# Chunk order in HBM for the own batch, the x1 scratch and the output: one 1 MB transfer per chunk in place of four of 2 KB pieces

**Profile.** How to read it: one execution, slowest core, us unless ns; L and a number is a source line. 1 busy time by engine, 2 the same in 40 slices (tenths; PEclk the granted TensorE clock), 3 DMA queues, 4 the chain that set the end, 5 groups by cost and what they waited for, 6 DMA issues and landing times.

```text
span 1307.3 us, 15876 instructions; the slowest of 8 cores (1294.1 to 1307.3 us)
## 1 busy us (share of the span) xinstructions
PE 888.3 (68%) x6567; PEld 311.4 (24%) x6567; DVE 836.5 (64%) x485; ACT 781.4 (60%) x909; POOL 56.6 (4%) x90
## 2 busy tenths in 40 slices
PE   5667566776766666767767666467878887799800
PEld 0111111111111111111111111134545556444300
DVE  2665877676776667767776678856767753477500
ACT  4777687777776777777777778356768773000000
POOL 1000000000000000000000000123330000000000
PEclk9999955555555655555555656688988899999955
DMA  9999999999999999999999994899999326999999
GB/s 292 335 344 335 345 342 337 340 345 333 343 341 338 342 340 338 343 336 343 335 342 344 336 341 152 220 239 259 288 256 251 90 83 186 195 240 249 274 291 261
DMA packets 92327, 380.60 MB, mean 291 GB/s; under 512 B 11264, under 2 KB 12512, under 8 KB 59232
## 3 DMA queue, kind: packets, MB, share of 16 engines
q1 hardware_dynamic: 67680, 327.07, 79.0%
q10 hardware_dynamic: 18432, 33.56, 9.2%
q0 software_dynamic: 6144, 18.95, 5.2%
HBM read 327.12 MB, written 52.43 MB: 290 GB/s over the span
## 4 chain that ended last, share of the span: by engine, by line
DMA 46%; SPq 19%; PE 16%; ACT 9%; issue 2%; DVE 1%; ACTq 0%; DVEq 0%
DMA ring<-in_x 43%; SPq L278 11%; SPq L267 9%; ACT area L377 6%; PE ps L961 5%; PE ps L802 3%; PE ps L756 2%; DMA out<-ring 2%; DMA ring<-x_scratch 1%; PE ps L815 1%; ACT area L361 1%; PE ps L834 1%; PE ps L776 1%; ACT area L373 1%; PE ps L946 1%
## 5 line engine op out<-in xcount | busy, mean ns | idle before, releaser
L522 DVE TENSOR_REDUCE x<-area 128x1 f32<-128x4096 f32 x126 | 556.7, 4420 | 240.3 <-ACT area L377 240.3
L756 PE MATMUL ps<-ring,negm_s 128*32 128x512 f32 x2048 | 479.0, 1029 | 148.6 <-DMA ring<-in_x 147.8
L377 ACT ACTIVATE area<-ring,x 128x4096 f32<-128x4096 f32 x126 | 467.3, 3708 | 11.6 <-DVE x L522 7.3
L776 PE MATMUL ps<-partial_sums,mean_s 128*128 128x1 f32 x256 | 72.0, 350 | 116.9 <-ACT area L361 116.1
L361 ACT ACTIVATE area<-ps 128x512 f32<-128x512 f32 x128 | 76.2, 595 | 124.2 <-PE ps L756 124.2
L776 PEld LDWEIGHTS ps<-partial_sums,mean_s 128*128 128x128 f32 x256 | 61.1, 297 | 334.9 <-ACT area L361 334.9
L756 PEld LDWEIGHTS ps<-ring,negm_s 128*32 128x32 f32 x2048 | 54.1, 139 | 362.7 <-DMA ring<-in_x 312.1
L640 DVE SCALAR_TENSOR_TENSOR ring<-ps,sc,ring 128x1024 f32<-128x1024 f32 x64 | 81.1, 1282 | 66.4 <-PE ps L802 65.5
L802 PE MATMUL ps<-area,weights_q 128*32 128x512 bf16 x1533 | 107.1, 416 | 10.6 <-DVE ring L640 4.9
L961 PE MATMUL ps<-area,rows_buf 128*128 128x512 f32 x256 | 110.3, 592 | 2.1 <-issue 1.3
L733 DVE TENSOR_TENSOR ring<-ps,ring 128x1024 f32<-128x1024 f32 x50 | 61.1, 1224 | 34.4 <-PE ps L961 25.7
(11 more groups left out here) (137 smaller groups left out, 370.1 us busy)
## 6 DMA issues: line engine op xcount, KB each, us to landing
ring<-in_x SPq DMA_DIRECT2D x256, 1024.0 KB, 33.4
ring<-in_x SPq DMA_DIRECT2D x128, 256.0 KB, 16.8
out<-ring ACTq DMA_DIRECT2D x100, 256.0 KB, 8.8
x_scratch<-ring POOLq DMA_DIRECT2D x72, 256.0 KB, 11.0
ring<-x_scratch SPq DMA_DIRECT2D x44, 256.0 KB, 14.9
area<-x_scratch SPq DMA_DIRECT2D x28, 256.0 KB, 8.7
out<-area ACTq DMA_DIRECT2D x28, 256.0 KB, 7.4
area<-in_rt SPq DMA_DIRECT2D x1, 4096.0 KB, 15.5
```

What stands on the lines that cost most here:

```text
L377: act.activation(squares_buf[:, n % 2], gslot(n % NGS), ACT.Square, bias=st(1, n), accum_out=st(2, n)).then_inc(squares_done, 1)
L522: nc.vector.tensor_reduce(st(3, n), squares_buf[:, n % 2], AXX, ALU.max).then_inc(largest_square_done, 1)
L756: last = mm(bank(n % 4)[32 * g:32 * g + 32, :], negm_s[:], gslot(n % NGS)[:, j * HW:(j + 1) * HW], start=(j < 4), stop=(j >= 4))
L776: mm(bank(4 + n % 4)[:, 0:1], mean_s[:], partial_sums[:, n:n + 1], start=True, stop=True).then_inc(group_mean_done, 1)
```

**Starting point.**

| | us |
|---|---|
| timed runs, median (lowest, highest) | 1333.05 (1324.99, 1335.62) |
| profiled execution, span of the slowest core (core 6) | 1307.3 |
| span of the fastest core | 1294.1 |
| TensorE matmul busy | 888.3 |
| VectorE busy | 836.5 |
| ScalarE busy | 781.4 |
| GpSimd busy | 56.6 |

**Reference program.**

```python
def _gn(v, G=16, eps=1e-5):
    B_, C_, H_, W_ = v.shape
    g = v.reshape(B_, G, C_ // G, H_, W_)
    m = jnp.mean(g, axis=(2, 3, 4), keepdims=True)
    s = jnp.var(g, axis=(2, 3, 4), keepdims=True)
    return ((g - m) / jnp.sqrt(s + eps)).reshape(v.shape)

# layer 0: quantised 3x3 convolution; q(t) = clip(round(t * 127 / max|t|), -127, 127),
# with the maximum over ALL of _gn(x), every batch
x = x + conv3x3(q(_gn(x)), q(weight)) * (sx * sw / 127**2) + bias
# layer 1: 2-D spectral convolution that keeps 32 x 16 modes
xf = jnp.fft.rfft2(_gn(x), norm='ortho')
y = jnp.einsum('ijab,ejab->eiab', R, xf[:, :, ix, :16])
x = x + irfft2(zeros.at[:, :, ix, :16].set(y), norm='ortho')
```

**Modification.** The host cuts every batch into chunks in the order in which a chunk lies in SBUF and hands the own one over as a further input, `xo`, of the shape [32, 128, 2048]. The scratch `x1` and the output have the same shape, and the host puts the output back in order. Each chunk is then one piece of 1 MB in HBM, 8 KB for each partition, and is moved by one transfer: 32 loads in place of 128, 18 stores to scratch in place of 72, 18 reloads in place of 72, 32 output stores in place of 128. The semaphore counts go from 64 to 16. `in_x`, the first stage and all compute instructions stay. Line numbers shift by 3 up to 13.

```diff
-    x1 = nc.dram_tensor("x1_scratch", [1, C, HW, HW], F32, kind="Internal").ap()
+    x1 = nc.dram_tensor("x1_scratch", [T, 128, FC], F32, kind="Internal").ap()
 
     x_chan = x.rearrange("b c (p j) w -> (b c) p (j w)", j=NJ)
-    x_rows = x[OWN:OWN + 1].rearrange("b c (n g r) w -> b n r c g w", g=4, r=4)
-    x1_rows = x1.rearrange("b c (n g r) w -> b n r c g w", g=4, r=4)
-    out_rows = out.rearrange("b c (n g r) w -> b n r c g w", g=4, r=4)
...
             def load(t):
-                for r in range(4):
-                    sp.dma_start(xslot(t % XS)[32 * r:32 * r + 32, :].rearrange("p (g w) -> p g w", g=4),
-                                 x_rows[0, t, r]).then_inc(chunk_landed[t % XS], 16)
+                sp.dma_start(xslot(t % XS), xo[t]).then_inc(chunk_landed[t % XS], 16)
...
-                sp.wait_ge(chunk_stored[(t - 1) % XS], ((t - 1) // XS + 1) * 64)
+                sp.wait_ge(chunk_stored[(t - 1) % XS], ((t - 1) // XS + 1) * 16)
...
-                    sp.wait_ge(out_stored[n % PL], n // PL * 64)
-                for r in range(4):
-                    sp.dma_start(place(n)[32 * r:32 * r + 32, :].rearrange("p (g w) -> p g w", g=4),
-                                 x1_rows[0, order(n), r]).then_inc(x1_landed[n % PL], 16)
+                    sp.wait_ge(out_stored[n % PL], n // PL * 16)
+                sp.dma_start(place(n), x1[order(n)]).then_inc(x1_landed[n % PL], 16)
...
                 pool.wait_ge(x1_half_done, 2 * t + 2)
-                for r in range(4):
-                    pool.dma_start(x1_rows[0, t, r],
-                                   xslot(t % XS)[32 * r:32 * r + 32, :].rearrange("p (g w) -> p g w", g=4)
-                                   ).then_inc(chunk_stored[t % XS], 16)
+                pool.dma_start(x1[t], xslot(t % XS)).then_inc(chunk_stored[t % XS], 16)
...
                 act.wait_ge(out_done, 2 * n + 2)
-                for r in range(4):
-                    act.dma_start(out_rows[0, order(n), r],
-                                  place(n)[32 * r:32 * r + 32, :].rearrange("p (g w) -> p g w", g=4)
-                                  ).then_inc(out_stored[n % PL], 16)
+                act.dma_start(out[order(n)], place(n)).then_inc(out_stored[n % PL], 16)
...
+    chunks = x.reshape(NB, C, HW // 16, 4, 4, HW).transpose(0, 2, 4, 1, 3, 5).reshape(NB, HW // 16, 128, NJ * HW)
+    arrays = dict(x=x, xo=chunks[0], wt=np.asarray(L0_conv_weight).transpose(1, 2, 3, 0),
...
-    out = nc.dram_tensor("out", [1] + list(x.shape[1:]), F32, kind="ExternalOutput").ap()
+    out = nc.dram_tensor("out", [HW // 16, 128, NJ * HW], F32, kind="ExternalOutput").ap()
```

More of the change, by code:

```diff
@@ L35, with build @@
 NK = 2 * NS
-def build(nc, x, wt, bias, rt, eh, ew, gh, ei, ident, mean, gsel, bsel, comb, gsum, gbc, pavg, negm, out):
+def build(nc, x, xo, wt, bias, rt, eh, ew, gh, ei, ident, mean, gsel, bsel, comb, gsum, gbc, pavg, negm, out):
     NB = x.shape[0]
@@ L302, in _ @@
             for kk in range(min(XS, KEPT)):
-                sp.wait_ge(chunk_stored[kk], len(range(kk, KEPT, XS)) * 64)
+                sp.wait_ge(chunk_stored[kk], len(range(kk, KEPT, XS)) * 16)
             for n in range(XS, T):
@@ L311, in _ @@
                 if n >= PL:
-                    sp.wait_ge(out_stored[n % PL], n // PL * 64)
-                for r in range(4):
-                    sp.dma_start(place(n)[32 * r:32 * r + 32, :].rearrange("p (g w) -> p g w", g=4),
-                                 x1_rows[0, order(n), r]).then_inc(x1_landed[n % PL], 16)
+                    sp.wait_ge(out_stored[n % PL], n // PL * 16)
+                sp.dma_start(place(n), x1[order(n)]).then_inc(x1_landed[n % PL], 16)
             for n in range(T - PL, T):
-                sp.wait_ge(out_stored[n % PL], (n // PL + 1) * 64)
+                sp.wait_ge(out_stored[n % PL], (n // PL + 1) * 16)
         @block.gpsimd
@@ L390, in scaled @@
             def scaled(t):
-                act.wait_ge(chunk_landed[t % XS], (t // XS + 1) * 64)
+                act.wait_ge(chunk_landed[t % XS], (t // XS + 1) * 16)
                 if t >= 2:
@@ L613, in quantise @@
                 g0 = 4 * (t % 4)
-                dve.wait_ge(chunk_landed[t % XS], (t // XS + 1) * 64)
+                dve.wait_ge(chunk_landed[t % XS], (t // XS + 1) * 16)
                 nc.vector.tensor_scalar(scaled_buf[:, t % 2, HF:2 * HF], xslot(t % XS)[:, HF:2 * HF], qtab[:, 0:1],
@@ L728, in _ @@
                 if n >= XS:
-                    dve.wait_ge(x1_landed[n % PL], (n // PL + (1 if n % PL >= XS else 0)) * 64)
+                    dve.wait_ge(x1_landed[n % PL], (n // PL + (1 if n % PL >= XS else 0)) * 16)
                 for h in range(2):
@@ L1018 @@
     R = R.transpose(0, 1, 3, 4, 5, 2).reshape(128, KM * KM * C)
-    arrays = dict(x=x, wt=np.asarray(L0_conv_weight).transpose(1, 2, 3, 0),
+    chunks = x.reshape(NB, C, HW // 16, 4, 4, HW).transpose(0, 2, 4, 1, 3, 5).reshape(NB, HW // 16, 128, NJ * HW)
+    arrays = dict(x=x, xo=chunks[0], wt=np.asarray(L0_conv_weight).transpose(1, 2, 3, 0),
                   bias=np.asarray(L0_conv_bias).reshape(C, 1), rt=R, **constants(NB))
@@ L1024 @@
         aps[name] = nc.dram_tensor(f"in_{name}", list(a.shape), F32, kind="ExternalInput").ap()
-    out = nc.dram_tensor("out", [1] + list(x.shape[1:]), F32, kind="ExternalOutput").ap()
+    out = nc.dram_tensor("out", [HW // 16, 128, NJ * HW], F32, kind="ExternalOutput").ap()
     build(nc, **aps, out=out)
-    feeds = [dict(shared, in_x=np.roll(x, -(c + 1), axis=0)) for c in range(NB)]
+    feeds = [dict(shared, in_x=np.roll(x, -(c + 1), axis=0), in_xo=np.ascontiguousarray(chunks[c]))
+             for c in range(NB)]
     r = run_bass_kernel_spmd(nc, feeds, core_ids=list(range(NB)))
-    return np.concatenate([r.results[c]["out"] for c in range(NB)])
+    outs = np.stack([r.results[c]["out"] for c in range(NB)]).reshape(NB, HW // 16, 4, C, 4, HW)
+    return np.ascontiguousarray(outs.transpose(0, 3, 1, 4, 2, 5)).reshape(NB, C, HW, HW)
```

**Outcome.** The kernel now needs 7.9% less time.

| | before | changed |
|---|---|---|
| timed runs, median | 1329.02 us (4 runs) | 1225.74 us (4 runs, 1224.78 to 1235.63) |
| ratio to before | | 0.921, 95% interval 0.917 to 0.925 |
| profiled execution, slowest core's span | 1307.3 us | 1224.7 us |
| its device time | not given | 1226.45 us |

The change made the kernel faster by 7.9%, some 105 us; the two medians themselves differ by 103.3. The forecast was 1243 us with a range of 1224 to 1288: the result lies in the range, but at its fast end, by rival D's 1229 and outside the 1233 to 1260 of the likeliest case.

A forecast was written before the change was run, and what follows sets the result against it. The prediction took full DMA engines at low rates to bound the kernel after 800 us. Gains of 57 us in the convolution stage and 33 in the output stage made 90, so 1333 - 90 = 1243 us, range 1224 to 1288.

The forecast's parts named there:

- rival D: Both stages: mixed traffic at 355 GB/s or so, convolution bound by compute alone, time 1229 us; chance 0.10.
- the likeliest case: Whole kernel: mixed traffic at 305 to 345 GB/s, time 1233 to 1260 us; chance 0.62.
- The second sign: Convolution stage: combine halves in the changed profile should run from 838 to about 1010 us.
- Issues count for nothing: DMA issue on SP and GpSimd: fewer issues save about 2.5 us per chunk on SP, hidden by transfers, counted at nothing.
- The rate is the whole of the change: Stages after 800 us: the whole gain comes from a higher DMA rate, strided reads at 231 GB/s seeming the slow part.
- Mixed traffic at 325 GB/s: Convolution and output stages: loads and stores together at 325 GB/s, bounds 267 and 340; output stage gains 33 us.
- The convolution stage is then bound by compute at 5.39 us a chunk: Convolution stage: chunks without load waits take 5.39 us; 62.6 us less 3 and 2.3 gives a 57 us gain.
- No change between the stages: Last combine to first output add: nobody waits for chunk transfers there, so no gain was counted.
- 25.8 us around the span: Outside the profiled span: the 25.8 us between span and timed median carry over unchanged.
- A: Convolution and output stages: only reads gain, mixed traffic at about 280 GB/s, time 1285 us; chance 0.20.
- B: After 800 us: the mix of cores and stages limits the rate, nothing gains, time 1333 us; chance 0.05.
- C: Stores: contiguous ones could be slower than strided ones; at 180 GB/s the time is 1369 us; chance 0.03.

The follow-up runs named there:

- split4: Changed kernel with chunk order in HBM kept, but four transfers of 32 partitions per chunk again: 1240.94 us, ratio 0.945 to the kernel before.
- columns4: Changed kernel with four transfers per chunk, each a quarter row of all 128 partitions: 1261.77 us, ratio 0.949 to the kernel before.
- piece2k: Changed kernel with one transfer per chunk, but chunks cut into 2 KB pieces 256 B apart: 1222.34 us, ratio 0.930 to the kernel before.
- pitch: Changed kernel with 8 KB pieces, channels 1 MB apart in HBM, four transfers per chunk: 1349.43 us, ratio 1.028 to the kernel before.
- padded: Kernel before with 4 KB of padding behind each channel of own batch, scratch and output: 1302.07 us, ratio 0.978.
- again: Kernel before once more, without an edit: median 1318.66 us, ratio 1.004; profiled execution 1314.95 us at a span of 1313.1.
- after2: Changed kernel once more, without an edit, on another chip: 1226.20 us, ratio 0.920 to the kernel before.
- undo_out: Changed kernel with the output stores alone back in the old layout, four transfers per chunk: 1255.88 us.

**Why the prediction held, and where it did not.**

*DMA sets the time of both stages, and compute would be the bound of the first only when loads are in time.* Held. The waits of `scaled` went from 60.9 us to none; the forecast said below 10. The second sign that it named did not come out: the combine halves take 183.3 us from first to last, where it had 838 to about 1010, 172.

*Issues count for nothing.* Not shown as stated. An issue on ScalarE's queue takes 0.34 us at the median against 1.05, as its queue has room, but the number of transfers could not be parted from their shape: split4 and columns4 both have four, and split4 loses 1.5% against piece2k on its own chip, columns4 3% against the changed kernel by ratio.

*The rate is the whole of the change, and it is low because the reads are strided.* The first half held, the second failed. Reads alone are at 220 to 234 GB/s in any layout as long as a transfer covers 32 partitions (before, pitch, padded, split4), and at 305 to 323 when it covers 128 (the first stage's 333 to 338 is of that kind too). So the copies of rows far apart in HBM, which the prediction took for kin of these 231 GB/s, don't account for them: with 4 KB of padding it is 234, in a contiguous chunk 228. The comparison of 231 with the first stage's 338 changed width, length and place together, and I read only the last two. The layout does matter, but where loads meet stores: 326 against 254 to 267 with 2 KB pieces 1 MB apart and 215 with 8 KB pieces.

*Mixed traffic at 325 GB/s.* 323 in the convolution stage, as taken, and 344 in the output stage from 1130 to 1180 us; stores alone run at 365, above the 340 that I had as the upper bound. This is the mis-sized term of the output stage: the 43 transfers took 136.1 us where 142.8 were forecast, a gain of 39.4 in place of 33.

*The convolution stage is then bound by compute at 5.39 us a chunk.* The place was right, the size was off: 5.97 us while the DMA engines are full, because TensorE waits for its instructions. I had taken the 5.39 us from stretches in which the DMA engines were idle, and from one pair of chunks at the start, where even the changed kernel still shows 5.41. That is 0.58 x 26 = 15 us more compute time, less 5.3 us that I gave away for the clock and for late loads; the stage gained 47.4 where 57 were forecast. That part of the stage is slow for lack of DMA time was not on my list of rivals.

*No change between the stages.* 7.4 us were gained there, 4.7 by a like reading of again and after2 (58.7 against 54.0 us from the last combine to the first add), which ran on unlike chips. TensorE's issue waits in this stretch are shorter: the chain of before has 4.11 us of them at 1115.44 us in the inverse along h, and the changed kernel's has none there; in the mixing both have one, of 3.45 and 3.21 us.

*25.8 us around the span.* Failed: 1.9 us. It did not harm the ratio much, since the gain was subtracted from the median, but the gain on chips of the slower kind is larger than the spans say, and that took the result from the forecast's 1243 to the edge of the range.

*The sum.* That the 90 us of the forecast lie near the 94.2 us of the table's last three rows is in part luck: 10 us too many for the convolution stage stand against 6 too few for the output stage and 7 between the stages that were put at nothing.

*The rivals.* A fell: undo_out costs 29.7 us, so stores gain from their form. B fell with reads at 305. C fell with stores at 365. D, mixed traffic at 355 and a convolution bound by compute alone, came nearest, with a time of 1229; in the mix its rate was not reached, in the stores alone it was passed.

**What to carry to other kernels.**

When a DMA-bound stage runs below the rate of another, compare the shapes of the transfers on both sides, SBUF partitions as well as HBM addresses, before naming a cause: here a transfer over 32 partitions held each direction near 220 to 280 GB/s, and scattered addresses held down the mix. Laying data out in HBM so that one transfer fills all 128 partitions from one stretch removes both at once. And where the DMA engines are full, take compute times from stretches where they are full too, and over many iterations, as the first seven showed no loss here, since TensorE's instructions come over the same engines.

**What was not expected of the hardware.**

Reads alone at 220 to 234 GB/s with DMA shares of 1.01 to 1.07 in four layouts: full engines don't mean full rate. Stores alone at 365 and 386 GB/s (changed kernel, piece2k), well above the 338 that the first stage reads at; while all eight cores of the changed kernel still store, from 1195 to 1203 us, each shows 347 to 353. 8 KB pieces 1 MB apart are slower in the mix (215) than 2 KB pieces 1 MB apart (267, and 254 in again), so longer pieces alone are no help; what makes them worse was not tried. And waits of TensorE of up to 6.21 us beside eight copies of 1 MB; in the changed kernel such waits stand 252 instructions apart, before the same matmuls in two profiles.
